# A fused Nystrom-attention and local-attention transformer kernel: another order of every engine's blocks in the main loop

**Profile.** How to read it: one execution, slowest core, us unless ns; L and a number is a source line. 1 busy time by engine, 2 the same in 40 slices (tenths; PEclk the granted TensorE clock), 3 DMA queues, 4 the chain that set the end, 5 groups by cost and what they waited for, 6 DMA issues and landing times.

```text
span 702.4 us, 27001 instructions; the slowest of 8 cores (693.1 to 702.4 us)
## 1 busy us (share of the span) xinstructions
PE 649.8 (93%) x10297; PEld 527.1 (75%) x10297; DVE 581.3 (83%) x1486; ACT 538.9 (77%) x1170; POOL 465.5 (66%) x467
## 2 busy tenths in 40 slices
PE   3699998789999999999999999999999999999897
PEld 1367797467778877888888888888788887778686
DVE  5657274689998999999999898998899999999984
ACT  2614533567788999889998899988899888888765
POOL 2493000688876888888888788887788866666331
PEclk9858998699999999999999999999999999999999
DMA  7520001132343222342224422253322422222200
GB/s 186 94 94 2 3 4 59 35 108 75 89 125 91 79 77 63 112 132 77 78 63 125 119 77 77 62 153 92 81 74 63 122 63 62 62 63 62 62 6 16
DMA packets 42352, 54.22 MB, mean 77 GB/s; under 512 B 13044, under 2 KB 19954, under 8 KB 42226
## 3 DMA queue, kind: packets, MB, share of 16 engines
q1 hardware_dynamic: 42226, 52.50, 27.4%
HBM read 19.64 MB, written 0.33 MB: 28 GB/s over the span
## 4 chain that ended last, share of the span: by engine, by line
PE 66%; issue 4%; ACT 4%; DVE 4%; POOL 1%; ACTq 0%; DVEq 0%; POOLq 0%
PE psum L1662 9%; PE psum L1649 8%; PE psum L1571 7%; PE psum L1531 6%; PE psum L1540 6%; PE psum L1533 5%; PE psum L1532 5%; PE psum L1609 3%; PE psum L1547 3%; PE psum L1632 3%; PE psum L1621 3%; PE psum L1565 2%; PE psum L1702 1%; PE psum L1626 1%; DVE ss L1398 1%
## 5 line engine op out<-in xcount | busy, mean ns | idle before, releaser
L1328 DVE TENSOR_TENSOR rc<-psum,tab 128x512 f32<-128x512 f32 x124 | 85.7, 691 | 22.0 <-ACT sq L1181 10.6
L1110 POOL TENSOR_TENSOR rc<-rc,rs 128x512 f32<-128x512 f32 x62 | 79.3, 1279 | 35.3 <-DVE rs L1328 35.3
L1076 POOL TENSOR_TENSOR qkn<-rc,r 128x512 f32<-128x512 f32 x62 | 64.7, 1043 | 53.0 <-DVE r L1452 53.0
L1531 PE MATMUL psum<-wqkv_hi,xs_hi 128*128 128x512 f32 x186 | 86.2, 464 | 6.1 <-DVE rs L1328 4.7
L1328 DVE TENSOR_TENSOR rs<-psum,tab 128x512 f32<-128x512 f32 x124 | 84.4, 681 | 0.0
L1082 POOL TENSOR_TENSOR rc<-rc,rs 128x512 f32<-128x512 f32 x62 | 79.6, 1284 | 0.3 <-DVE rs L1328 0.3
L1124 POOL TENSOR_TENSOR e<-e,rden 128x512 f32<-128x512 f32 x62 | 64.6, 1043 | 22.8 <-DVE rden L1419 22.8
L1533 PE MATMUL psum<-wqkv_hi,xs_lo 128*128 128x512 f32 x186 | 75.2, 405 | 0.0
L1398 DVE TENSOR_REDUCE ss<-sq 128x16 f32<-128x1024 f32 x62 | 75.0, 1210 | 0.0
L1532 PE MATMUL psum<-wqkv_lo,xs_hi 128*128 128x512 f32 x186 | 74.7, 402 | 0.0
L1218 ACT COPY pT<-psum 64x512 f32<-64x512 f32 x124 | 71.9, 580 | 0.7
(11 more groups left out here) (213 smaller groups left out, 1701.7 us busy)
## 6 DMA issues: line engine op xcount, KB each, us to landing
v<-vtok SPq DMA_DIRECT2D x186, 128.0 KB, 2.4
stage<-in_L_ffn_Wqkv SPq DMA_DIRECT2D x36, 256.0 KB, 3.5
v<-vtok SPq DMA_DIRECT2D x124, 64.0 KB, 2.0
wo_sb<-in_L_ffn_Wo SPq DMA_DIRECT2D x6, 512.0 KB, 5.4
w_sb<-in_L_ffn_W SPq DMA_DIRECT2D x6, 341.0 KB, 4.7
xtok<-in_hidden SPq DMA_DIRECT2D x1, 768.0 KB, 7.9
consts<-in_constants SPq DMA_DIRECT2D x1, 768.0 KB, 13.2
w_sb<-in_L_ffn_W SPq DMA_DIRECT2D x6, 128.0 KB
```

Of the source, the lines that this page charges most:

```text
L1110: nc.gpsimd.tensor_tensor(whole, whole, rs[:, u.half, 0, :, :, :].rearrange("p h f d -> p (h f d)"), ALU.add)\
L1328: last = nc.vector.tensor_tensor(out, by_head, tab[:, u.layer % 2, i, u.t:u.t + 1, :].rearrange("p t (f d) -> p t f d", f=2) .broadcast_to ...
L1531: nc.tensor.matmul(out_bank, xs_hi[:, u.slot, :], wqkv_hi[:, lb, c], start=True, stop=False)
```

**Timings so far.**

| what | value |
|---|---|
| time, median of 3 runs | 702.18 us (700.82 to 731.1) |
| profiled execution: span of the slowest core (7) | 702.4 us |
| spans of the 8 cores | 693.1 to 702.4 us |
| busy share of the span: PE, DVE, ACT, POOL | 93%, 83%, 77%, 66% |
| busy in 200 to 600 us, of 400 us: PE | 389.6 us |
| the same: DVE, ACT, POOL | 361.8, 357.4, 317.0 us |
| k's transposes (L1547) of three steps in a row start at | 301.93, 309.56, 319.17 us |

**Computes.**

```python
xn = layernorm(x)                        # x: 2 x 2048 x 128
x = x + nystrom_attention(xn) + ffn_stack(xn)

def ffn_stack(x):                        # 6 layers, 16 heads of 64, window 32
    for i in range(6):
        x = attn_layer(shift_tokens(x), Wqkv[i], q_scale[i], k_scale[i], Wo[i]) + x
        x = ffn_layer(shift_tokens(x), ln_g[i], ln_b[i], W1[i], b1[i], W2[i], b2[i]) + x
    return x

def attn_layer(x, Wqkv, qs, ksc, Wo):
    q, k, v = split(x @ Wqkv)            # each by head
    q, k = l2norm(q) * qs, l2norm(k) * ksc
    q, k = rotary(q, scale), rotary(k, 1 / scale)
    sim = where(mask, -big, q @ k_of_two_windows.T * 8)
    return (softmax(sim) @ v_of_two_windows) @ Wo

def ffn_layer(x, g, b, W1, b1, W2, b2):
    a, gate = split((normalize(x) * g + b) @ W1 + b1)
    return (a * gelu(gate)) @ W2 + b2
```

**Patch.** Only the order in which each engine issues its blocks is changed; the waits stay as they are, and the load of gelu's table, so far put in by the compiler, is written out. TensorE: the product of the mask with the identity, so far the head of `scores` behind its waits for q and k, is a block of its own (`mask_in`) ahead of v's projection; `x_turn` goes ahead of `value`; `project_out` goes from the end of a step to the head of the next, with lag 6 for 5. ScalarE: the two table loads around gelu become blocks; gelu goes ahead of `v_copy`, the load of the exp table behind `k_halo`; `ffn_root` goes behind `qk_root`; `x_high` ahead of `k_square`. VectorE: `denominators` ahead of `squares`, `reciprocals` ahead of `attention_add`, `ffn_moments` ahead of `maximum`, `ffn_normal` ahead of `ffn_aggregate` and `subtract`. GpSimd: its whole list is written a step ahead, and the weights' low parts and tables go from between `k_normal` and `q_sine` to behind `x_low`. The written-out tail is adapted (left out here, it is in the same manner).

```diff
                                 rd1[:, t % 2, :].unsqueeze(2).broadcast_to([P, NH, NM]), ALU.mult).then_inc(d_n, 1)
 
     def step(at):
-        run(q_normal, at(1))
-        run(k_sine, at(1))
-        run(k_normal, at(1))
-        run(low_and_tables, at(0))
-        run(q_sine, at(0))
         run(x_low, first_half(at(-1)))
+        run(low_and_tables, at(-1))
         run(p_normal, at(2))
+        run(q_normal, at(0))
+        run(k_sine, at(0))
+        run(k_normal, at(0))
+        run(q_sine, at(-1))
     pipeline(step, -1, N_UNITS)
 
...
 
                 @block.scalar
                 def _(act):
...
                                         bias=par[0:FROWS[k], u.layer, B_GATE + k:B_GATE + k + 1])
         last.then_inc(f2_gelu, 1)
 
+    def gelu_set(u):
+        nc.scalar.preload_act_table_set("gelu_and_others")
+
+    def exp_set(u):
         nc.scalar.preload_act_table_set("natural_log_exp_and_others")
 
     def w_high_part(u):
...
         nc.scalar.copy(p1T[:, t % 2, :, :], psum[:, 2 * 512:4 * 512].rearrange("p (n c) -> p n c", n=PAIRS)).then_inc(d_pT, 1)
 
     def step(at):
+        run(ffn_root, tile(at(7)))
+        run(gelu_set, tile(at(8)))
         run(gelu, tile(at(8)))
+        run(v_copy, at(1))
         run(w_high_part, at(0))
         run(k_halo, at(1))
+        run(exp_set, tile(at(8)))
         run(q_square, at(0))
         run(exponent, at(2))
+        run(x_high, first_half(at(-1)))
         run(k_square, at(0))
-        run(x_high, first_half(at(-1)))
         run(q_copy, at(1))
         run(xn_copy, tile(at(7)))
         run(p_copy, at(3))
         run(k_copy, at(1))
-        run(ffn_root, tile(at(6)))
         run(o_copy, at(4))
         run(qk_root, at(0))
-        run(v_copy, at(0))
     y_copy()
     pipeline(step, -1, 1)
     y_fold_copy()
     pipeline(step, 1, N_UNITS)
 
...
 
                 @block.vector
                 def _(dve):
...
         last.then_inc(fin_add, 1)
 
     def step(at):
+        run(denominators, at(3))
+        run(squares, at(1))
+        run(reciprocals, at(3))
+        run(attention_add, tile(at(6)))
+        run(guard, at(1))
+        run(k_rotate, at(1))
+        newton(at(1), tile(at(7)))
+        run(ffn_moments, tile(at(6)))
         run(maximum, at(2))
         run(hidden, tile(at(8)))
-        run(ffn_moments, tile(at(6)))
+        run(ffn_normal, tile(at(7)))
         run(ffn_aggregate, tile(at(6)))
+        run(ffn_variance, tile(at(6)))
         run(subtract, at(2))
-        run(ffn_normal, tile(at(7)))
-        run(ffn_variance, tile(at(6)))
         run(ffn_add, tile(at(8)))
         run(q_rotate, at(0))
-        run(squares, at(0))
-        run(denominators, at(2))
-        run(attention_add, tile(at(5)))
-        run(reciprocals, at(2))
-        run(guard, at(0))
-        run(k_rotate, at(0))
-        newton(at(0), tile(at(6)))
     pipeline(step, -1, N_UNITS)
 
...
 
                 @block.tensor
                 def _(pe):
...
         after(pe, pT_ready, min(u.g + 4, N_UNITS - 1))
         up(u, bX, FF, f2_gate)
 
+    def mask_in(u):
+        after(pe, sub_done, u.g - 1)
+        nc.tensor.matmul(bS[:, :], identb[:, :], mask[:, 0 if u.t == HALO_TILES else 1, :], start=True, stop=True)
+
     def scores(u):
-
         after(pe, qb_ready, u.g)
         after(pe, kb_ready, u.g)
-        after(pe, sub_done, u.g - 1)
-        nc.tensor.matmul(bS[:, :], identb[:, :], mask[:, 0 if u.t == HALO_TILES else 1, :], start=True, stop=True)
         for c in range(UP):
             for w in range(WINS):
                 i = ((c // 2 * 2 + w // 2) * 2 + c % 2) * 2 * WIN
...
         last.then_inc(fin_mm, 1)
 
     def step(at):
+        run(project_out, at(6))
         run(k_turn, at(2))
+        run(mask_in, at(2))
         run(v_project, at(1))
         run(gate, tile(at(8)))
         run(scores, at(2))
+        run(x_turn, tile(at(6)))
         run(value, tile(at(8)))
-        run(x_turn, tile(at(6)))
         run(k_project, at(0))
         run(q_project, at(0))
         run(ffn_out, tile(at(8)))
...
         run(xn_turn, tile(at(7)))
         run(q_turn, at(1))
         run(weighted, at(4))
-        run(project_out, at(5))
     y_turn()
     pipeline(step, -1, 1)
     y_folds()
     pipeline(step, 1, N_UNITS)
 
...
 
 # ---- launch: each core has its batch's tokens and its slab's; its output is the slab, of which it owns the end ----
 _SHARED = ["L0_attn_Wqkv", "L0_attn_bqkv", "L0_attn_Wout", "L0_attn_bout", "L0_ffn_Wqkv", "L0_ffn_q_scale", "L0_ffn_k_scale",
```

More of the change, by code:

```diff
@@ L1133, in step @@
                     def step(at):
-                        run(q_normal, at(1))
-                        run(k_sine, at(1))
-                        run(k_normal, at(1))
-                        run(low_and_tables, at(0))
-                        run(q_sine, at(0))
                         run(x_low, first_half(at(-1)))
+                        run(low_and_tables, at(-1))
                         run(p_normal, at(2))
+                        run(q_normal, at(0))
+                        run(k_sine, at(0))
+                        run(k_normal, at(0))
+                        run(q_sine, at(-1))
                     pipeline(step, -1, N_UNITS)
-                    k_sine(unit(61)); q_normal(unit(61)); k_normal(unit(61)); p_normal(unit(60)); own_normal(0); own_normal(1)
-                    p_normal(unit(61)); own_normal(2); own_normal(3); own_normal(4)
+                    p_normal(unit(60)); own_normal(0); own_normal(1); p_normal(unit(61)); own_normal(2); own_normal(3)
+                    own_normal(4)
                 @block.scalar
@@ L1295, in _ @@
                     pipeline(step, 1, N_UNITS)
[L1297 to L1302, removed]
+                    ffn_root(unit(55)); v_copy(unit(61)); k_halo(unit(61)); o_copy(unit(58)); exponent(unit(60))
+                    q_copy(unit(61)); xn_copy(unit(55)); p_copy(unit(59)); own_exponent(0); k_copy(unit(61))
+                    gelu_set(unit(55)); gelu(unit(55)); exp_set(unit(55)); p_copy(unit(60)); o_copy(unit(59))
+                    exponent(unit(61)); own_exponent(1); own_p_copy(0); ffn_root(unit(57)); o_copy(unit(60))
+                    own_exponent(2); own_p_copy(1); xn_copy(unit(57)); p_copy(unit(61)); own_exponent(3)
+                    gelu_set(unit(57)); gelu(unit(57)); exp_set(unit(57)); own_p_copy(2); ffn_root(unit(59))
+                    o_copy(unit(61)); own_exponent(4); xn_copy(unit(59)); own_p_copy(3); ffn_root(unit(61))
+                    gelu_set(unit(59)); gelu(unit(59)); exp_set(unit(59)); xn_copy(unit(61)); own_p_copy(4)
+                    gelu_set(unit(61)); gelu(unit(61)); exp_set(unit(61))
                 @block.vector
@@ L1491, in step @@
                     def step(at):
+                        run(denominators, at(3))
[6 more added lines that the diff above has]
+                        run(ffn_moments, tile(at(6)))
                         run(maximum, at(2))
                         run(hidden, tile(at(8)))
-                        run(ffn_moments, tile(at(6)))
+                        run(ffn_normal, tile(at(7)))
                         run(ffn_aggregate, tile(at(6)))
+                        run(ffn_variance, tile(at(6)))
                         run(subtract, at(2))
-                        run(ffn_normal, tile(at(7)))
-                        run(ffn_variance, tile(at(6)))
                         run(ffn_add, tile(at(8)))
                         run(q_rotate, at(0))
-                        run(squares, at(0))
-                        run(denominators, at(2))
-                        run(attention_add, tile(at(5)))
-                        run(reciprocals, at(2))
-                        run(guard, at(0))
-                        run(k_rotate, at(0))
-                        newton(at(0), tile(at(6)))
                     pipeline(step, -1, N_UNITS)
-                    ffn_normal(unit(55)); maximum(unit(60)); newton(None, None); subtract(unit(60)); own_maximum(0)
+                    squares(unit(61)); denominators(unit(59)); reciprocals(unit(59)); guard(unit(61)); k_rotate(unit(61))
+                    newton(unit(61), unit(55)); ffn_normal(unit(55)); maximum(unit(60)); subtract(unit(60)); own_maximum(0)
                     own_subtract(0); denominators(unit(60)); reciprocals(unit(60)); attention_add(unit(57))
@@ L1515, in _ @@
                     ffn_variance(unit(57)); own_maximum(2); own_add(0); own_subtract(2); newton(None, unit(57))
-                    ffn_normal(unit(57)); newton(None, None); own_maximum(3); own_subtract(3); attention_add(unit(59))
-                    own_denominators(2); own_add(1); own_reciprocals(2); own_denominators(3); own_reciprocals(3)
-                    own_maximum(4); ffn_moments(unit(59)); hidden(unit(57)); ffn_aggregate(unit(59)); own_subtract(4)
+                    ffn_normal(unit(57)); own_maximum(3); own_subtract(3); attention_add(unit(59)); own_denominators(2)
```

(18 more changed lines are left out.)

**After the run.** About level: a run takes 0.4% more time than it did.

The changed kernel took 704.13 us (median of 20 runs) beside 700.81 us for the kernel before (20 runs): ratio 1.004, 95% interval 1.0025 to 1.0055. It is slower by 0.4%, where a gain was forecast. A few executions of each kernel fell in a slower state with a lower granted clock (up to 754 us); the ratios here leave them out. The profiled execution spans 703.1 us (core 1; the cores lie between 698.0 and 703.1 us).

The account below looks back on a forecast made before the run. TensorE was taken to set the main loop's pace, at 17.24 us a pair of steps. A gain of some 0.45 us a pair over 28 full pairs, 12 us, gave 690 us, range 678 to 703 us.

Parts of the forecast that it names:

- The output projection and most of GpSimd's shift only rename the step: same neighbours, no time.: Moving TensorE's output projection and most GpSimd blocks across the step boundary was put at no time, their neighbours staying the same.
- TensorE sets the pace, with three stops to be taken out: Main loop: TensorE waits about 0.4 us before xn's transpose, 0.38 before the mask's product, 0.24 before the FFN's output product.
- xn and mask: Plain step: xn made ahead of the 0.69 us subtraction saves 0.3 to 0.4 us; mask during k's copy saves about 0.2.
- Gelu 0.24 us sooner: Gate step: gelu, no longer behind v's copy of 0.58 us, ends sooner; the FFN's output product gains 0.24 us.
- v's copy 0.3 us of waiting: Gate step: v's copy, now after table load and gelu, makes q's projection wait for its bank; 0.3 us taken back.
- 0.45 us a pair: Net gain per pair of steps: 0.35 + 0.2 + 0.24 - 0.3, some of it to be lost to VectorE, 90% busy.
- The rival of the prediction: v's copy behind gelu holds q's projection beyond the three stops' gain, some 0.15 us a pair net: 706 us; no separate chance.

**Why the prediction was wrong.**

The measured change is +0.4% (704.13 us beside 700.81, ratio 1.0025 to 1.0055); the forecast was a gain of some 12 us, to 690. A gate step is one with the tile's feed-forward blocks, a plain step one without; a pair of the two took 17.24 us before.

**The main cause.** The change moved GpSimd's `low_and_tables` from between k's normalisation and q's sine sum to behind `x_low`. There, in 12 of the 25 plain steps between 200 and 640 us, its subtraction of 1.27 us (a weights' low part) starts just as VectorE reaches `guard`, a clamp of 128x16 numbers. The clamp ends only when the subtraction ends: it took 1.28 us for 0.14 before. `k_rotate` stands behind it on VectorE, and k's projection on TensorE waits for `k_rotate` (15.3 us in 400 us; 0.8 us before). Such a step takes 8.55 us instead of 7.62, while a plain step without a low part or a table fell to 7.12. With that one block put back the kernel took 691.34 us (0.9858 of before); with that one block moved in the kernel before it took 714.83 us (1.0209). With the order left as changed and the clamp written as a reduction it took 690.2 us (0.9851). So the rest of the change is worth about 1.4%, and this move costs about 1.8 to 2.1%.

**"The output projection and most of GpSimd's shift only rename the step: same neighbours, no time."** This is the step that failed. It speaks of the blocks whose neighbours stay, and it passed over the one block whose neighbours do change, as its word "most" concedes; that block entered the sum at nothing, without a reason. Its move alone cost 14.5 us (714.83 beside 700.32). That the other blocks of the shift cost nothing was not tested apart. GpSimd does have slack (66% busy), but when it works matters to VectorE.

**TensorE sets the pace, with three stops to be taken out** (ahead of the transpose of the normalised tokens xn, ahead of the mask's product, ahead of the FFN's output product). Right for the kernel before, and the stops went: in 400 us the idle weight loads ahead of xn's transpose fell from 7.5 to 0.6 us, the mask's from 11.2 to none, and `ffn_out`'s from 15.1 to 1.7. In plain steps xn and mask were put at 0.35 + 0.2 = 0.55 us; in those with neither a low part nor a table the step lost 0.50 us. The two were not run apart.

**Gelu 0.24 us sooner, v's copy 0.3 us of waiting.** The wait came, in every gate step (4.0 us of idle products and 15.1 us of idle weight loads in 400 us). But the sum of the two terms, a loss of 0.06 us, was mis-sized: with v's copy put back ahead of gelu, gate steps took 9.75 us instead of 9.49 with a low part and 9.99 instead of 9.73 without low part or table, and the kernel 706.95 us. So the new place of gelu and v's copy is worth 0.26 us in a gate step. (In the pairs with a low part the plain step got 0.24 us shorter by putting it back, so there the pair gains nothing.)

**A second price that was not foreseen.** `reciprocals` was moved one block ahead on VectorE, and it releases GpSimd's softmax product, which in gate steps without low part or table now runs when the clamp comes:

```profile
640.40 0.19 DVE L1428 RECIPROCAL rden<-den 128x8 f32<-128x8 f32 x1
640.51 0.54 DVE L1422 TENSOR_TENSOR xa<-psum,xa 64x128 f32<-64x128 f32 x2
641.08 0.67 DVE L1433 TENSOR_SCALAR ss<-ss 128x16 f32<-128x16 f32 x1
```

```profile
640.67 1.04 POOL L1124 TENSOR_TENSOR e<-e,rden 128x512 f32<-128x512 f32 x1 [0.30 <-DVE rden L1428]
```

The clamp takes 0.66 to 0.67 us in all of them, and the step 9.73 us, 0.12 us longer than before. With the clamp written as a reduction it takes 9.35 us.

**0.45 us a pair** (the terms add up to 0.49). A pair free of low parts and tables now takes 7.12 + 9.73 = 16.85 us, 0.39 less than 17.24. That this comes near the forecast is in part luck: the gate step holds a gain that was not forecast and the clamp's wait, which was not either, and without that wait such a pair takes 7.12 + 9.35 = 16.47 us, 0.77 less. A pair with low parts takes 8.55 + 9.49 = 18.04 us, 0.80 more. Low parts are in about half of all pairs.

**The rival of the prediction** was that v's copy behind gelu would cost more than the stops give, 706 us. The time came near, but for another reason: putting the copy back made the kernel slower (706.95 us). That the kernel with the clamp as a reduction took 690.2 us, the number forecast, is luck as well: a larger gain per pair, less what the low parts still cost.

On why the clamp waits, the Trainium skill, page "SBUF — State Buffer", section "Who interferes with whom", says that GpSimd and VectorE share one pair of SBUF ports as an exclusive lock, which a `tensor_scalar` in a two-port mode, or (against a GpSimd operation that reads SBUF) an operation with two SBUF inputs, has to hold, while a `tensor_reduce` never contends. The traces agree: the clamp waits for GpSimd's end and takes 0.19 us as a reduction, and the two-input square takes up to 0.99 us. Whether the clamp runs in a two-port mode no trace here shows.

**What to carry to other kernels.**

When a block moves on one engine, list what the other engines do at that time, and not only who waits for it by semaphore: a short VectorE clamp or two-input operation on a critical path can last as long as the GpSimd operation beside it. Look for it by the longest and the median duration of one small instruction and by ends that coincide, since the wait is booked as busy time of the instruction and the list of waits has only those who come late behind it. Where the order can't be had, look for another form of the same operation that is not held up: here a reduction over pairs did the clamp's work, and the kernel took 690.2 us for 704.13 with the order unchanged. Look then for what waits in its place: the next two-input operation did.

**What the runs showed of the hardware.**

- A TENSOR_SCALAR of 128x16 f32 from SBUF to SBUF took 0.12 to 0.14 us with no GpSimd operation beside it, 0.17 to 0.18 us where one ended within 0.15 us of its start, and up to 1.29 us where one ran on, ending 0.03 to 0.04 us after that one ended. In the kernel before this had already happened to 18 of 58 of them: from 200 us on it cost at most 0.26 us each, and the steps took no longer for it; two ahead of 200 us took 0.91 and 0.95 us.
- Not every VectorE operation waits. Of 59 TENSOR_REDUCE from PSUM (L1345 in the changed kernel) 29 lay wholly inside a GpSimd operation, and none of them took over 0.68 us (0.67 to 0.69 for the others); nor were 21 RECIPROCALs of 128x8 (0.19 to 0.20 us) or 28 TENSOR_SCALARs of one element per partition (L1383, 0.15 to 0.16 us) longer that lay wholly inside one.
- The two-input operations of the root do wait: the TENSOR_TENSOR of 128x16 in 11 of 58 cases in the changed kernel, and the SCALAR_TENSOR_TENSOR behind it in 3, each to the end of a GpSimd operation.
